# A gated attention and mixture-of-experts layer: another order of the engines in the attention loop, and one-hots made by one compare

**Profiler page.** How to read it: one execution, slowest core, us unless ns; L and a number is a source line. 1 busy time by engine, 2 the same in 40 slices (tenths; PEclk the granted TensorE clock), 3 DMA queues, 4 the chain that set the end, 5 groups by cost and what they waited for, 6 DMA issues and landing times.

```text
span 1999.7 us, 37501 instructions
## 1 busy us (share of the span) xinstructions
PE 1843.7 (92%) x12993; PEld 1334.9 (67%) x12993; DVE 1533.0 (77%) x2977; ACT 1226.1 (61%) x1795; POOL 1063.4 (53%) x817
## 2 busy tenths in 40 slices
PE   6777777764999999999999999999999999999997
PEld 2444444553777777777777777777777777777775
DVE  3787888986777777777777777777777777777773
ACT  4665666644666666666666666666666666666662
POOL 1000000006666666777666766766666766666661
PEclk9988888766999999999999999999999999999999
DMA  5336533324999999999999999999999999999993
GB/s 205 124 144 235 197 133 137 148 98 149 294 309 290 292 295 305 309 308 308 304 289 291 295 308 310 308 306 301 291 290 299 308 309 308 308 295 293 290 302 60
DMA packets 90075, 516.99 MB, mean 259 GB/s; under 512 B 16816, under 2 KB 19376, under 8 KB 64944
## 3 DMA queue, kind: packets, MB, share of 16 engines
q1 hardware_dynamic: 46304, 357.59, 45.2%
q0 software_dynamic: 43008, 151.04, 32.6%
q10 hardware_dynamic: 720, 7.86, 1.0%
HBM read 409.21 MB, written 107.22 MB: 258 GB/s over the span
## 4 chain that ended last, share of the span: by engine, by line
PE 76%; issue 19%; POOL 2%; DVE 2%; ACT 1%; DMA 0%; POOLq 0%; SPq 0%; DVEq 0%; ACTq 0%
PE ps_gu L471 50%; PE ps_d L480 25%; POOL norm L1013 1%; POOL xg L1042 1%; PE ps_t L379 0%; PE ps_j L379 0%; DMA b_qk<-in_bqT 0%; PE ps_s L390 0%; DVE at L797 0%; DVE at L796 0%; PE ps_t L400 0%; ACT junk L541 0%; ACT junk L534 0%; DVE split_d L916 0%; DVE piece_table L897 0%
## 5 line engine op out<-in xcount | busy, mean ns | idle before, releaser
L1042 POOL DMA_INDIRECT xg<-h_rows,g_idx x512 | 727.9, 1422 | 190.9 <-issue 135.3
L471 PE MATMUL ps_gu<-xT,split_g 128*128 128x256 bf16 x4608 | 535.7, 273 | 23.9 <-DVE xT L937 23.9
L471 PE MATMUL ps_gu<-xT,split_u 128*128 128x256 bf16 x4608 | 534.4, 273 | 0.0
L480 PE MATMUL ps_d<-split_d,act 128*128 128x512 bf16 x2304 | 510.6, 380 | 3.5 <-DVE act L926 3.5
L471 PEld LDWEIGHTS ps_gu<-xT,split_g 128*128 128x128 bf16 x4608 | 451.4, 98 | 90.4 <-issue 24.1
L471 PEld LDWEIGHTS ps_gu<-xT,split_u 128*128 128x128 bf16 x4608 | 450.9, 98 | 52.2
L480 PEld LDWEIGHTS ps_d<-split_d,act 128*128 128x128 bf16 x2304 | 226.0, 98 | 264.2 <-issue 7.7
L671 ACT ACTIVATE ob<-ps_d,wcol 128x512 f32<-128x512 f32 x256 | 171.4, 687 | 348.0 <-PE ps_d L480 348.0
L1062 POOL DMA_INDIRECT out<-ob,s_idx x128 | 205.0, 1602 | 302.4 <-ACT ob L671 220.5
L932 DVE STREAM_TRANSPOSE xt<-xg 128x512 f32<-128x512 f32 x256 | 166.5, 689 | 159.8 <-DMA xg<-h_rows,g_idx 159.8
L916 DVE TENSOR_TENSOR split_d<-raw_d,split_d 128x1536 bf16<-128x1536 f32 x128 | 219.3, 1755 | 79.7 <-ACT split_d L648 79.7
(11 more groups left out here) (96 smaller groups left out, 1504.7 us busy)
## 6 DMA issues: line engine op xcount, KB each, us to landing
raw_d<-in_wd SPq DMA_DIRECT2D x63, 1536.0 KB
raw_g<-in_wg SPq DMA_DIRECT2D x62, 1536.0 KB
raw_u<-in_wu SPq DMA_DIRECT2D x62, 1536.0 KB
h_rows<-hrow SPq DMA_DIRECT2D x34, 640.0 KB, 2.9
xb<-in_x SPq DMA_DIRECT2D x32, 512.0 KB, 3.3
out<-xb SPq DMA_DIRECT2D x32, 512.0 KB, 2.6
xg<-h_rows,g_idx POOLq DMA_INDIRECT x512
ctx_sb<-in_ctxT SPq DMA_DIRECT2D x4, 1024.0 KB, 6.1
```

Source lines behind the costliest of these rows:

```text
L471: mm = pe.matmul(ps_gu[m][:, t, :], w[:, wi, k, m * P:(m + 1) * P], xT[u][:, k, xi, :], start=(k == 0 and (wi, xi) == (0, 0)), stop=(k == ...
L480: mm = pe.matmul(ps_d[n][:], act[u][:, ai, m, half * P:(half + 1) * P], split_d[:, wi, m, c * NH:(c + 1) * NH], start=(m == 0 and (wi, ai) ...
L1042: p.indirect_dma_start(out=xg[u][:, g, :], out_offset=None, in_=h_rows, in_offset=bass.IndirectOffsetOnAxis(ap=g_idx[u][:, g:g + 1].bitcas ...
```

**Starting point.**

| what | before |
|---|---|
| median of 3 runs | 2001.27 us (1998.32 to 2002.17) |
| the profiled execution, its own time | 2001.4 us |
| its span in the trace | 1999.7 us |
| PE busy | 1843.7 us (92%) |
| DVE busy | 1533.0 us (77%) |
| ACT busy | 1226.1 us (61%) |
| PE busy from 190.00 to 255.91 us | 49.91 of 65.91 us, granted clock 0.90 |
| PE busy from 500 to 530 us | 30.00 of 30 us, granted clock 0.95 |

**Reference program.**

```python
# x: (4, 1024, 1024), ctx: (4, 1024, 256); all float32. mask is (1024, 1024), kpm (4, 1024)
def attention(q, k, attn_mask, key_padding_mask, qc_score, Wq, bq, Wk, bk):
    qp = einsum('bsh,oh->bso', q, Wq) + bq
    kp = einsum('bth,oh->bto', k, Wk) + bk
    scores = einsum('bsh,bth->bst', qp, kp) * 256 ** -0.5 * qc_score
    return softmax(where(attn_mask[None] | key_padding_mask[:, None], -inf, scores), axis=-1)

def moe(h, gate_w, wg, wu, wd):          # T = 4096 tokens, E = 64 experts, K = 8, CAP = 256, I = 384
    probs = softmax(h @ gate_w.T)
    w, sel = top_k(probs, K); w = w / sum(w)
    pos = place of each (token, choice) within its expert, in order of tokens; valid = pos < CAP
    inp = the tokens of each expert, by place                          # (E, CAP, H)
    out = (silu(inp @ wg) * (inp @ wu)) @ wd
    return sum over a token's choices of w * valid * out at its place

x = x + tanh(g_xattn) * attention(ctx, ctx, mask, kpm, layernorm(x), Wq, bq, Wk, bk)
x = x + tanh(g_ffn) * moe(layernorm(x), gate_w, wg, wu, wd)
```

**Modification.** Four things change in the attention loop. (1) PE, for each tile: the projection comes first, then logits, scores, `turn_h`, `positions` and `places`, and `places` is of tile g-2; before, scores came first and the projection stood just before `turn_h`. (2) ACT does the projection's eviction before `expert_weights` and `normalize` before `x_sum`. (3) DVE computes `both` (the two masks' sum) three tiles ahead, `row_max` one tile ahead with its second step later, and the expert weights' row (`row_weights`) of tile g-3 apart from `route`; steps of one tile are dealt out between those of others. PE's `positions` waits for the first step of `route` (`pos_used`) instead of its last. (4) The 16 compares of a tile become one compare over 128 x 2048 elements with a broadcast operand on both sides, followed by one multiply of 128 x 1024 by the token's number; places and counting numbers are laid out in pairs, and `spot` becomes bf16. SyncE stores h one tile later.

```diff
--- before.py
+++ after.py
@@ -122,11 +122,11 @@
         empty = sb("empty", [P, 2, E], F32, a_mem)
         fill = sb("fill", [P, 2, E], F32, a_mem)
         token_no = sb("token_no", [P, N], F32, a_mem)
-        count_up = sb("count_up", [P, P], BF16, a_mem)
+        count_up = sb("count_up", [P, P, 2], BF16, a_mem)
         where8 = [sb(f"where8_{i}", [P, TOPK], I32, a_mem) for i in range(2)]
         halves = sb("halves", [P, 2, TOPK], I32, a_mem)
-        spot = [sb(f"spot{i}", [P, 2, TOPK], F32, a_mem) for i in range(2)]
-        at = [sb(f"at{i}", [P, 2, TOPK, P], F16, a_mem) for i in range(2)]
+        spot = [sb(f"spot{i}", [P, 2, TOPK], BF16, a_mem) for i in range(2)]
+        at = [sb(f"at{i}", [P, 2, TOPK // 2, P, 2], F16, a_mem) for i in range(2)]
         gates = sb("gates", [P, 2], F32, a_mem)
         tanh_g = sb("tanh_g", [P, 2], F32, a_mem)
         w_qk = sb("w_qk", [P, 2, CC, D], F32, a_mem)
...
@@ -336,8 +339,8 @@
                     load_x(g + 3)
                 sp.wait_ge(x1_ready, g + 1)
                 sp.dma_start(out[g * P:(g + 1) * P, :], xb[g % 4][:]).then_inc(x1_stored[g % 4], 16)
-                if g >= 2:
-                    store_h(g - 2)
+                if g >= 3:
+                    store_h(g - 3)
 
                 if j == 0 and b < B - 2:
                     sp.wait_ge(proj_done, 8 * (b + 1))
...
@@ -412,7 +415,7 @@
 
                 pe.wait_ge(chosen, g + 1)
                 if g:
-                    pe.wait_ge(routed, g)
+                    pe.wait_ge(pos_used, g)
                 pe.matmul(ps_p[:], before[:], sel[g % 2][:], start=True, stop=False)
                 pe.matmul(ps_p[:], ones[:], taken[g % 2][:], start=False, stop=True).then_inc(pos_done, 1)
 
@@ -420,7 +423,7 @@
 
                 pe.wait_ge(hot, g + 1)
                 for k in range(TOPK):
-                    mm = pe.matmul(ps_w[:, 0], at[g % 2][:, 0, k], at[g % 2][:, 1, k],
+                    mm = pe.matmul(ps_w[:, 0], at[g % 2][:, 0, k // 2, :, k % 2], at[g % 2][:, 1, k // 2, :, k % 2],
                                    start=(g == 0 and k == 0), stop=(g == N - 1 and k == TOPK - 1))
                 mm.then_inc(placed, 1)
 
@@ -438,20 +441,19 @@
             project(0, 7)
             pe.wait_ge(small_loaded, 16 * SMALL)
             pe.wait_ge(consts_made, CONSTS)
-            for g in range(N + 3):
+            for g in range(N + 2):
+                if g + TB < N:
+                    project(g // TB + 1, g % TB)
+                if 1 <= g <= N:
+                    logits(g - 1)
                 if g + 2 < N:
                     scores(g + 2)
-                if 1 <= g <= N:
-                    logits(g - 1)
-                if g >= 3:
-                    places(g - 3)
-                for c in ((0, 1) if g == 0 else (g + 1,)):
-                    if c + TB < N:
-                        project(c // TB + 1, c % TB)
                 if g < N:
                     turn_h(g)
                 if 1 <= g <= N:
                     positions(g - 1)
+                if 2 <= g < N + 2:
+                    places(g - 2)
                 if g == N:
                     counts()
 
@@ -579,6 +581,8 @@
                 s.wait_ge(chosen, g + 1)
                 if g:
                     s.wait_ge(ew_done, g)
+                if g >= 2:
+                    s.wait_ge(routed, g - 1)
                 s.activation(e8[:], top[u][:], ACT.Exp, bias=ntop[u][:], accum_out=e8sum[u][:])
                 s.activation(ew[u][:], lg[u][:], ACT.Exp, bias=ntop[u][:]).then_inc(ew_done, 1)
 
@@ -606,15 +610,14 @@
                     x_square(g + 2)
                 if g < N:
                     x1_square(g)
+                if g + TB < N:
+                    project_out(g // TB + 1, g % TB)
                 if g >= 2:
                     expert_weights(g - 2)
-                for c in ((0, 1) if g == 0 else (g + 1,)):
-                    if c + TB < N:
-                        project_out(c // TB + 1, c % TB)
+                if g < N:
+                    normalize(g)
                 if g + 3 < N:
                     x_sum(g + 3)
-                if g < N:
-                    normalize(g)
                 if g == TB:
                     first_weights(0)
                 if g == TB + 2:
@@ -743,8 +746,10 @@
 
             def both(g):
 
+                if g % TB == 0 and g:
+                    key_mask(g // TB)
                 v.wait_ge(kpm_used, g // TB + 1)
-                return chain.mark(v.tensor_tensor(both_add[:, g % 2], mask_add[:, g % TB], kpm_add[:], ALU.add))
+                v.tensor_tensor(both_add[:, g % 2], mask_add[:, g % TB], kpm_add[:], ALU.add).then_inc(both_made, 1)
 
             def minus_mean1(g):
 
@@ -754,26 +759,28 @@
                 v.tensor_tensor(nbias[g % 2][:], nmean1[:, g % 4:g % 4 + 1], norm[g % 2][:, 0:1], ALU.mult
                                 ).then_inc(nbias_ready, 1)
 
-            def row_max(g, both_at):
+            def row_max(g):
 
                 u = g % 2
                 c = sc[u]
                 v.wait_ge(scores_used, g + 1)
-                chain.wait(both_at)
+                v.wait_ge(both_made, g + 1)
                 t = chain.mark(v.tensor_tensor_reduce(zb[u][:], zb[u][:], both_add[:, u], 1.0, -3.0e38, ALU.add,
                                                       ALU.max, c[:, 3:4]))
+                yield
                 v.wait_ge(norm_ready, g + 1)
                 chain.wait(t)
                 v.scalar_tensor_tensor(c[:, 2:3], c[:, 3:4], -1.0, norm[u][:, 1:2], ALU.mult, ALU.mult
                                        ).then_inc(z_ready, 1)
+                yield
 
             def route(g):
 
                 u = g % 2
                 v.wait_ge(pos_done, g + 1)
-                t = chain.mark(v.scalar_tensor_tensor(q_[:], sel[u][:], -BIG, ps_p[:], ALU.mult, ALU.add))
-                yield
-                chain.wait(t)
+                v.scalar_tensor_tensor(q_[:], sel[u][:], -BIG, ps_p[:], ALU.mult, ALU.add).then_inc(pos_used, 1)
+                yield
+                v.wait_ge(pos_used, g + 1)
                 t = chain.mark(v.scalar_tensor_tensor(key[:], q_[:], -float(E), expert_no[:], ALU.mult, ALU.subtract))
                 yield
                 chain.wait(t)
@@ -792,15 +799,25 @@
                 v.wait_ge(spots_ready, g + 1)
                 if g >= 2:
                     v.wait_ge(placed, g - 1)
-                for k in range(TOPK):
-                    v.tensor_scalar(at[u][:, 0, k], count_up[:], spot[u][:, 0, k:k + 1], None, ALU.is_equal)
-                    last = v.tensor_scalar(at[u][:, 1, k], count_up[:], spot[u][:, 1, k:k + 1], token_no[:, g:g + 1],
-                                           ALU.is_equal, ALU.mult)
-                last.then_inc(hot, 1)
-                yield
+                v.tensor_tensor(at[u][:].rearrange("p a h n k -> p (a h) n k"),
+                                count_up[:].unsqueeze(1).to_broadcast([P, TOPK, P, 2]),
+                                spot[u][:].rearrange("p a (h k) -> p (a h) k", k=2).unsqueeze(2).to_broadcast([P, TOPK, P, 2]),
+                                ALU.is_equal).then_inc(one_hot, 1)
+                yield
+                v.wait_ge(one_hot, g + 1)
+                v.tensor_scalar(at[u][:, 1], at[u][:, 1], token_no[:, g:g + 1], None, ALU.mult).then_inc(hot, 1)
+                yield
+
+            def row_weights(g):
+
+                u = g % 2
                 v.wait_ge(ew_done, g + 1)
-                chain.link(v.reciprocal(r8[:, 0:1], e8sum[u][:]))
-                chain.link(v.tensor_tensor(r8[:, 1:2], r8[:, 0:1], tanh_g[:, 1:2], ALU.mult))
+                t = chain.mark(v.reciprocal(r8[:, 0:1], e8sum[u][:]))
+                yield
+                chain.wait(t)
+                t = chain.mark(v.tensor_tensor(r8[:, 1:2], r8[:, 0:1], tanh_g[:, 1:2], ALU.mult))
+                yield
+                chain.wait(t)
                 v.tensor_scalar(hrow[g % 4][:, :, QH:QW], ew[u][:].unsqueeze(1).to_broadcast([P, QS, E]), r8[:, 1:2], None,
                                 ALU.mult).then_inc(routed, 1)
                 yield
@@ -843,47 +860,56 @@
             x_variance(1).then_inc(var_ready, 1)
             v.wait_ge(consts_made, CONSTS)
             scaled_scores(0)
-            row_max(0, both(0))
-            for g in range(N):
+            both(0)
+            both(1)
+            for _ in row_max(0):
+                pass
+            both(2)
+            for g in range(N + 3):
                 u, f = g % 2, g % 4
                 c = sc[u]
-                places = route(g - 2) if g >= 2 else iter(())
-
+                places = route(g - 2) if 2 <= g < N + 2 else iter(())
+                weighted = row_weights(g - 3) if g >= 3 else iter(())
+                picked = choose(g - 1) if 1 <= g <= N else iter(())
+                highest = row_max(g + 1) if g + 1 < N else iter(())
+
+                if g + 1 < N:
+                    scaled_scores(g + 1)
```

(59 more changed lines are left out.)

**Estimate beforehand.** The prediction took a PE-ACT-PE loop of waits as the bound, then DVE: 9.6 us of work plus gaps make 10.3 us a tile instead of 12.65, 31 times, 73 us less. It forecast 1928 us, range 1910 to 1956.

**Outcome.** New time over old: 0.947, so faster.

The changed kernel takes 1894.03 us (median of 4 runs, 1892.59 to 1895.96) against 2000.26 us for the kernel before (median of 4 runs), timed beside it: a ratio of 0.947, with a 95% interval of 0.9453 to 0.9486.

A forecast was written before the change was run, and what follows sets the result against it.

The forecast's parts named there:

- The projection's ring sets the pace, and the new order opens it: Attention loop: waits PE-ACT-PE around the projection set 12.65 us a tile; projecting first should close PE's 2.94 us gap.
- should shrink a little: Attention loop, PE: its 10.30 us of work a tile, at a granted clock of 0.87, would shrink slightly with fewer gaps.
- DVE's 10.80 us become 9.6: Attention loop, DVE: busy time a tile falls from 10.80 to 9.6 us through cheaper one-hots, and DVE becomes the limit.
- 1.2 us off: DVE's one-hots: 3.2 us of 16 compares become one compare of 1.2 to 1.4 us and a multiply of at most 0.69.
- Gaps and handovers: Attention loop: waits added to DVE's 9.6 us of work, making some 10.3 us a tile.
- 10.3 us a tile: Attention loop: the forecast length of a tile after the change, against 12.65 us before.
- 31 x 2.35 = 73 us: Attention loop: the whole forecast gain, 31 x (12.65 - 10.3) us, all on the path; nothing in the expert stage changes.
- a slow compare: DVE, slower case: the compare with two broadcast operands takes some 5 us; with the new wait 2021 us; chance of slower 0.04.
- a new wait across the engines: Attention loop, slower case: the new order adds a wait of 1 us or so, alongside the slow compare; chance of slower 0.04.
- 13.3 us a tile: Attention loop: the tile's length with both the slow compare and the new wait, giving a kernel of 2021 us.
- a compare at half the rate: DVE, milder case: only the compare runs at half the rate, DVE needs about 10.8 us, and the gain is some 45 us.

**Why the prediction was wrong.**

**The main cause of the measured outcome.** The change took 106 us off (2000.26 to 1894.03 us) because it removed two limits that lay close together, so that removing either alone brought only part of its worth. The first was a ring PE-ACT-PE around the projection: PE projected, ACT evicted, summed and normalised, and PE idled 2.94 us before it could transpose, with its clock lowered to 0.87 and its scores at 4.9 to 5.3 us instead of 3.65. The second was VectorE, busy for 10.80 us of a tile of 12.85. With the new order alone the kernel took 1935.8 us (62 us less); with the new one-hots alone 1981.6 us (16 us less). The two parts add up to 78 us and together give 106: the one-hots are worth 16 us in the old order and 42 us in the new one, where VectorE is the limit as long as the small compares are there. With only the projection put back behind the scores in the changed kernel, it took 2051.3 us, 157 us more: nearly all of its tiles with a projection took 14.5 to 17.0 us, and its last tiles, without one, 9.26 us as in the changed kernel. So the new order hangs on the projection's place. What the projection's move would bring in the old order without the order's other steps (`normalize` ahead of the sum of x on ACT, the row maximum a tile ahead on VectorE) was not run.

**"The projection's ring sets the pace, and the new order opens it": right.** PE's gap went from 2.94 to 0.60 us and ACT's wait for the projection from 4.90 us to none. PE's work "should shrink a little": it shrank by 1.64 us (10.30 to 8.66), since the granted clock rose to 1.00; in a window of the kernel before that starts 4.87 us later it was 9.92 us, so the size depends on the tile.

**"DVE's 10.80 us become 9.6": wrong, and the step that failed.** They became 8.61 us. The prediction had them as the tile's limit once the ring was open, so this term set its sum. About 0.3 us of the error is the one-hots. The prediction took 1.2 us off for them, bounding the multiply by the 0.69 us of the mask sum; it cost 0.40 us, and the one-hots went from 3.09 to 1.53 us. The other 0.66 us was left out altogether: the change deals small dependent steps of one tile out between those of another. With the order alone and the old compares, DVE's work was 10.14 us. In the kernel before a step that needs the one before it starts 0.20 to 0.26 us after it (260.22 and 260.42 us, 266.81 and 267.06 us); where the new order puts a step of another chain behind the same steps, that one starts 0.07 to 0.13 us after them. A diff that only reorders instructions can shorten an engine's own work, and the prediction priced it as if it could only move waits.

**"Gaps and handovers" of 0.7 us a tile: right in size, by luck in what fills it.** Steady tiles have 9.26 us with 8.61 us of DVE work, 0.65 us apart, of which 0.58 us are one wait for GpSimd that the sum did not name. So 10.3 us a tile should have read 9.3. In the mean it is 9.52 us, as some tiles are longer: three take 11.4 to 11.7 us, where ACT waits 2.28 and 2.09 us for x to be loaded, and behind the first of these waits PE's logits take 3.63 us instead of 1.95. The forecast of 31 x 2.35 = 73 us became 31 x 3.13 = 97 us.

**Left out of the sum:** the stretch behind the loop, where the routing of the last tiles runs alone. It was 45.9 us and is 40.8. Three rounds of one-hots stand in it; with the one-hots alone it was 42.5 us and with the order alone 43.8, so both parts shortened it.

**The rivals.** The prediction's ways to end slower were a slow compare and a new wait across the engines. The compare with two broadcast operands did not run at half the rate of the mask sum: 2048 elements took 1.22 us, against 0.69 us for 1024 there. A new wait across engines did appear, 0.58 us a tile on DVE and 1.47 us on ACT, but it was smaller than what went. The rivals' prices were too mild by the prediction's own numbers. The 13.3 us a tile for a compare of 5 us are DVE's work alone (10.8 - 3.2 + 5 + 0.69); with the gaps of 0.7 us and the new wait of 1 us they would be about 15. With the same gaps, a compare at half the rate would leave about 11.5 us a tile and a gain of some 35 us, not 45.

**What sets the pace now** is read from traces and not settled by a run of its own. From one reciprocal on DVE (152.61 us) the chain goes through DVE's own work, the update of x and the one compare among it, to the variance of x1 at 156.22 us; ACT's sum for it was ready at 155.75, so here the chain waits behind the compare. Then come the power on GpSimd, `nbias` (158.09), `normalize`, the sum of x and the exponential on ACT, and the next reciprocal at 161.87 us, with handovers of under 0.1 us: 9.26 us. DVE's work plus its one wait come to nearly the same. When the power was shortened from 1.60 to 0.93 us by moving DVE's steps, the kernel took 1891.4 us, the same as the changed kernel's 1894.0 within the noise: the ring lost only the 0.18 us by which `normalize` came earlier.

**What to carry to other kernels.**

- Where a ring of waits and an engine's own work are within about a sixth of each other, price a change of both together, and price each alone: here the parts gave 62 and 16 us, both gave 106. A part that tests as nearly worthless may be worth several times as much once the other limit is gone.
- When dependent small steps of one tile are dealt out between those of another, count the engine's work anew, step start to step start. Here the new order alone took 0.66 us of 10.80 off.
- Put the producer of the longest handover first in an engine's round, and work of another tile behind it. A gap on PE should be priced with the slower matmuls that follow it (logits 3.68 us instead of 1.95 and scores 6.01 instead of 3.65 at a granted clock of 0.70).

**What the runs showed of the hardware.**

- GpSimd's power on 128 x 2 elements took 0.69 us in most tiles of the kernel before, where the row maximum on VectorE (128 x 1024, two inputs) came 0.5 us behind its start. It took 1.60 us when that pass started before it, in the changed kernel and in the two made from it that kept this order (the one with the small compares and the one with the projection put back), 1.67 us in the first two tiles of the kernel before, where the pass also started first (41.15 against 41.27 us), and 0.93 us with the pass moved away but a multiply of 128 x 1024 in its place. The Trainium skill ("GPSIMD Engine Reference", "8. Key points") says that GpSimd shares its SBUF interfaces with VectorE and contends with instructions that have two SBUF inputs or run in a 2-port mode; these rows agree, and show that two elements a partition are enough to be held up for most of a pass.
- One compare of 128 x 2048 elements with a broadcast on both operands took 1.22 us, with the places laid out in pairs of bf16. The Trainium skill ("VectorE: DVE Perf Modes", "The perf-mode tier table (the rule you actually need)") has 1224 ns for a bf16 `tensor_tensor` of 2048 elements; the trace agrees, so the broadcasts cost nothing here. Whether it takes the pairs for that is not shown: no other layout was run.
